# Four heads' high and low parts in one 128-row tile, the first token row by transfer, and a new order of a transformer layer with router and MLP

### Which function is being tuned?

```python
def _L0_tok_ref(x, weight, weighted_sum):
    return jnp.einsum('bhid,oi,od->bho', x, weighted_sum, weight)

# attention: 16 heads of 16 over 513 tokens (a class token comes first)
score = jnp.einsum('bhqd,bhkd->bhqk', Q, K) / jnp.sqrt(jnp.asarray(D_K, x.dtype))
score = score + mask
score = score - jnp.max(score, axis=-1, keepdims=True)
score = jnp.exp(score)
score = score / jnp.sum(score, axis=-1, keepdims=True)
out = jnp.einsum('bhqk,bhkd->bhqd', score, V)
...
# feed-forward: router over 8 experts, best two kept
logits = jnp.einsum('bsh,he->bse', x, router_w) + router_b
...
t = jnp.einsum('bsh,ehr->bser', x, w1)
t = t * mw[..., None]
mixed = jnp.einsum('bser,erf->bsf', t, w2)
h = jax.nn.gelu(mixed, approximate=False)
out = jnp.einsum('bsf,fh->bsh', h, lin2_w) + lin2_b

h = _L0_tok_ref(x, L0_tok_weight, L0_tok_weighted_sum)
h = jnp.concatenate([jnp.broadcast_to(cls_tok, (h.shape[0], 1, h.shape[2])), h], axis=1)
h = h + attention(_layernorm(h))
h = h + feed_forward(_layernorm(h))
```

### What does the change do?

- The token weights (`ws`) move from ScalarE's queue to the head of SyncE's queue, ahead of x. Row 0 of the token weight comes by a transfer of 128 rows, and TensorE spreads only rows 1 to 3.
- `parts` no longer holds high parts in one tile and low parts in another. It holds, for each half u of a 128-row tile (four heads), the high parts in rows u and the low parts in the other 64 rows. Stacking then takes one product of 128 rows in place of two of 64 rows for each half, and the class-key and router products put the columns of high and low parts side by side. Each high part and each low part is written by two instructions of 64 rows.
- The last output tile is finished by VectorE and stored from ScalarE's queue; its neighbour stays with ScalarE and SyncE.
- `parts` now shares its memory with the raw second-layer weights' neighbours, so their first split waits for the stacks. The order (WEAVE) and the number of warm-up products change.

```diff
-WARM = (7, 4)
+WARM = (6, 4, 3)
...
-    "t": [("warm", WARM[0]), ("spread",), ("warm", WARM[1])] + [("tok", pair, d) for pair, d in TOK_ORDER],
+    "W": [("warm", n) for n in WARM],
+    "p": [("spread",)],
+    "t": [("tok", pair, d) for pair, d in TOK_ORDER],
...
-ktttxttxew ttwhhttwwy tyyxklknnn enlehNtqlq qqssshNvNi simNmhvmlm QmQQhmuSQm
-miSeSuScAA cAAlMaMaaa AMaaaAaAac AMaaaaaaaa aaaMlMhaMa MaMMcaMMUa BhMhlahbMM
-aMBaBMMaBB lUBBbbbbba bBlaBbBbbb bBrBbBbBbb lbbBrbbbBr bbbbbbrbbb rrbdbrbgdr
-ggbfbfggfg fgbbffgfgg fgggfgfffg gffffff
+WWkkwwwpwy Wyxttxytxl nenhnttttl eknetNhqqq qvsNhNlssi NmmQQQmQvs SelSimMmum
+MmhAiSSmlc MhhMcAAMau AMaaMMaAMa AaaUMAacaa AaaMMahaBa aaaBMaBaMa lcMBaBhlMh
+bbbbaMMbBb aBBbUaabbB bBaBabbBBa aBlBbbbBbb babbbbbbbb bbrbhdbbrr rbldrbrbgb
+grggbfffgg bfrgffgggg fgfffggffg fgfffflf
...
-                for name, tile, picks in (("stack_k", HT + half, (K_HIGH, K_LOW)), ("stack_q", half, (Q_HIGH, Q_LOW))):
+                for name, tile, which in (("stack_k", HT + half, 1), ("stack_q", half, 0)):
                     ps, full = scores.use(pe, (name, i, part_of))
-                    for part, which in enumerate(picks):
-                        for u in range(2):
-                            ins = T.matmul(ps[:, u, 0:HALF], pick[rows_of(u), which, b, :], parts[rows_of(u), part, tile, cols],
-                                           start=(part == 0), stop=(part == 1))
+                    for u in range(2):
+                        ins = T.matmul(ps[:, u, 0:HALF], pick[:, which, u, b, :], parts[:, u, tile, cols], start=True, stop=True)
                     ins.then_inc(full, 1)
...
                 for i, t in enumerate(half_tiles(p)):
                     for j in range(HT):
-                        ins = three(ps[:, NH * i:NH * (i + 1)], ((0, kblk_hi), (0, kblk_lo), (1, kblk_hi)),
-                                    lambda a: parts[:, a, j, t * P:(t + 1) * P], lambda b: b[:, j, :], i == 0 and j == 0, j == HT - 1)
+                        for u in range(2):
+                            c = 2 * NH * i + 8 * (2 * j + u)
+                            ins = T.matmul(ps[:, c:c + 8], parts[:, u, j, t * P:(t + 1) * P], kblk[:, j, u, :, :].rearrange("p c h -> p (c h)"),
+                                           start=(i == 0 and j == 0 and u == 0), stop=True, skip_group_check=True)
...
+            sp.dma_start(ws_sb[:, :, :], wsT.rearrange("(p j) o -> p j o", j=2)).then_inc(ws_in, 16)
             for d in range(DD):
...
             def high(w):
                 ready, value, dst, _, loaded = WEIGHTS[w]
                 act.wait_ge(ready, value)
+                if w == 4:
+                    general.taken(act, ("cs", 0))
+                    general.taken(act, ("cs", 1))
+                    for i in range(PAIRS):
+                        scores.taken(act, ("stack_k", i, 1))
                 A.activation(dst, loaded, ACT.Copy).then_inc(w_hi_ready, 1)
 
-            act.dma_start(w_line[:, :, :], wrow[0:1, :, :]).then_inc(w_line_in, 16)
-            act.dma_start(ws_sb[:, :, :], wsT.rearrange("(p j) o -> p j o", j=2)).then_inc(ws_in, 16)
+            act.dma_start(w_first[:, :], wrow[:, 0, :]).then_inc(w_first_in, 16)
+            act.dma_start(w_line[:, :, :], wrow[0:1, 1:DD, :]).then_inc(w_line_in, 16)
...
-                A.activation(parts[:, 0, j, HALF * half:HALF * (half + 1)], ps[:, c0:c0 + HALF], ACT.Copy).then_inc(part_hi, 1)
+                for u in range(2):
+                    ins = A.activation(parts[rows_of(u), u, j, HALF * half:HALF * (half + 1)], ps[rows_of(u), c0:c0 + HALF], ACT.Copy)
+                ins.then_inc(part_hi, 1)
...
-                ins = V.tensor_tensor(parts[:, 1, j, cols], ps[:, c0:c0 + HALF], parts[:, 0, j, cols].bitcast(F32), ALU.subtract)
-                if has_cls(j, half):
-                    ins = V.tensor_copy(kc[:, j - HT:j - HT + 1], ps[:, 0:1])
+                for u in range(2):
+                    ins = V.tensor_tensor(parts[rows_of(1 - u), u, j, cols], ps[rows_of(u), c0:c0 + HALF], parts[rows_of(u), u, j, cols].bitcast(F32),
+                                          ALU.subtract)
+                    if has_cls(j, half):
+                        for v in range(2):
+                            ins = V.tensor_copy(kc[rows_of(v), j - HT, u:u + 1], ps[rows_of(u), 0:1])
                 ins.then_inc(free, 1)
...
+            def store(p):
+                if p:
+                    n = columns(p)
+                    dve.wait_ge(stored, HT * 16)
+                    dve.wait_ge(lin_full, 2 * HT)
+                    V.tensor_scalar(outT[:, 1, 0:n], ffn_sums[p][1][:, 0:n], lb_sb[:, 1:2], None, ALU.add).then_inc(last_ready, 1)
```

More of the change, by code:

```diff
@@ L35 @@
 ROW_M = 3 * DK
-Q_HIGH, Q_LOW, K_HIGH, K_LOW = range(4)
-BLOCKS = {Q_HIGH: (0, 1), Q_LOW: (2,), K_HIGH: (0, 2), K_LOW: (1,)}
+BLOCKS = (((0, 1), (2,)), ((0, 2), (1,)))
 QK_ORDER = (0, 2, 1, 3)
@@ L41 @@
 G_SLOTS = 3
-WARM = (7, 4)
+WARM = (6, 4, 3)
 SPLIT = (1, 2, 3)
 TOK_ORDER = ((0, 0), (1, 0), (0, 1), (0, 2), (0, 3), (1, 1), (1, 2), (1, 3))
+TOK_FIRST = [next(d for pair, d in TOK_ORDER if pair == q) for q in range(2)]
+TOK_LAST = [[d for pair, d in TOK_ORDER if pair == q][-1] for q in range(2)]
 EARLY = 8
@@ L212, in build @@
         maskq = sb("maskq", [P, P], BF16)
-        headmask = sb("headmask", [P, HT, NH])
+        headmask, heads4 = sb("headmask", [P, 2, 4]), sb("heads4", [P, 4])
         lower = sb("lower", [P, NE, NE], BF16)
-        zeros, ones, w_line = sb("zeros", [P, 512], BF16), sb("ones", [1, P]), sb("w_line", [1, DD, D])
+        zeros, ones = sb("zeros", [P, 512], BF16), sb("ones", [1, P])
+        w_first, w_line = sb("w_first", [P, D]), sb("w_line", [1, DD - 1, D])
         wo_sb = sb("wo_sb", [P, HT, D])
         w1_hi, w1_lo = sb("w1_hi", [P, HT, NE * RK], F32R), sb("w1_lo", [P, HT, NE * RK], F32R)
-        rw_sb, rw_hi, rw_lo = sb("rw_sb", [P, HT, NE]), sb("rw_hi", [P, HT, NE], F32R), sb("rw_lo", [P, HT, NE], F32R)
+        rw_sb, rw_both = sb("rw_sb", [P, HT, NE]), sb("rw_both", [P, HT, 2, NE], F32R)
         rb_sb, lb_sb = sb("rb_sb", [P, NE]), sb("lb_sb", [P, HT])
-        _, x_raw, _, w2_raw, _, lw_raw, x_hi, x_lo, wtok_hi, wtok_lo, w2_hi, w2_lo, lw_hi, lw_lo = overlay(
+        _, x_raw, _, w2_raw, _, lw_raw, parts, x_hi, x_lo, wtok_hi, wtok_lo, w2_hi, w2_lo, lw_hi, lw_lo = overlay(
             [("over_x_hi", [P, DD, 2, S], F32), ("x_raw", [P, DD, 2, S], F32)],
             [("over_w2_hi", [P, NC, F], F32), ("w2_raw", [P, NC, F], F32), ("over_lw_hi", [P, NF, D], F32), ("lw_raw", [P, NF, D], F32)],
+            [("parts", [P, 2, 4, S], F32R)],
             [("x_hi", [P, DD, 2, S], F32R), ("x_lo", [P, DD, 2, S], F32R), ("wtok_hi", [P, DD, 2, D], F32R), ("wtok_lo", [P, DD, 2, D], F32R)],
@@ L232, in build @@
              ("zT_hi", [P, HT, P + S], F32R), ("zT_lo", [P, HT, P + S], F32R)])
-        parts, pt = overlay([("parts", [P, 2, 4, S], F32R)], [("pt", [P, PT_SLOTS, 2, 512], F32)])
+        pt = sb("pt", [P, PT_SLOTS, 2, 512])
         ws_sb, at = overlay([("ws_sb", [P, 2, D], F32)], [("at", [P, NT, D], F32)])
@@ L276, in build @@
         ffn_sums = ((double[1][:, 0, :], double[1][:, 1, :]), (bank[2], bank[3]))
-        w_line_in, ws_in, cls_in, wqk_in_s, wv_in_s, w1_in_s, small_in, w2_in, lw_in = (
-            sem(n) for n in ("w_line_in", "ws_in", "cls_in", "wqk_loaded", "wv_loaded", "w1_loaded", "small_in", "w2_in", "lw_in"))
+        w_first_in, w_line_in, ws_in, cls_in, wqk_in_s, wv_in_s, w1_in_s, small_in, w2_in, lw_in = (
+            sem(n) for n in ("w_first_in", "w_line_in", "ws_in", "cls_in", "wqk_loaded", "wv_loaded", "w1_loaded", "small_in", "w2_in", "lw_in"))
         x_in = [[sem(f"x_in{d}{j}") for j in range(2 if d == 0 else 1)] for d in range(DD)]
@@ L342, in w_count, with token_row @@
             return 1 if w < 4 else 2
-        def spread_row(d):
-            return double[0][:, d // 2, D * (d % 2):D * (d % 2 + 1)]
+        def token_row(d):
+            return double[0][:, (d - 1) // 2, D * ((d - 1) % 2):D * ((d - 1) % 2 + 1)] if d else w_first[:, :]
         def by_parity(a):
@@ L383, in spread @@
                 for i in range(2):
-                    ins = T.matmul(double[0][:, i, :], ones[:, :], w_line[:, 2 * i:2 * i + 2, :].rearrange("p d o -> p (d o)"), start=True, stop=True)
+                    rows = slice(2 * i, min(2 * i + 2, DD - 1))
+                    ins = T.matmul(double[0][:, i, 0:D * (rows.stop - rows.start)], ones[:, :], w_line[:, rows, :].rearrange("p d o -> p (d o)"),
+                                   start=True, stop=True)
                 ins.then_inc(spread_full, 1)
@@ L398, in tok @@
                         ps, cols = tok_sums[pair][:, D * (t % 2):D * (t % 2 + 1)], slice(t * P, (t + 1) * P)
-                        first, last = d == 0 and j == 0 and t % 2 == 0, d == DD - 1 and j == 1
+                        first, last = d == TOK_FIRST[pair] and j == 0 and t % 2 == 0, d == TOK_LAST[pair] and j == 1
```

(50 more changed lines are left out.)

31 lines of the change are left out of this document (17 added, 14 removed).

### Where does the old version spend its time?

One profiled execution on the slowest core, in us unless ns is written; L12 is line 12 of the kernel. 1 busy time (PEld: TensorE's weight loads), 2 busy tenths in 40 slices (PEclk: granted clock), 3 DMA queues, 4 the chain that ended last, 5 costly groups with the idle time before them and its releaser, 6 DMA issues.

```text
span 174.5 us, 2927 instructions; the slowest of 8 cores (172.9 to 174.5 us)
## 1 busy us (share of the span) xinstructions
PE 153.1 (88%) x1117; PEld 115.7 (66%) x1117; DVE 91.6 (52%) x211; ACT 73.6 (42%) x136; POOL 38.5 (22%) x56
## 2 busy tenths in 40 slices
PE   7926999887999888887949999899998999999991
PEld 2305898767578575444529555566777997999991
DVE  0048965768428574558894777332142566721120
ACT  2046303354222648464011906986512247831631
POOL 6001004105000014950511141867310100000000
PEclk9999999978558999999995589999999999999998
DMA  5998000399100000000000000000000000000011
GB/s 100 300 284 250 1 4 0 77 274 340 35 0 0 4 0 8 0 2 0 4 0 4 0 4 0 4 4 4 0 4 0 0 0 4 0 0 4 7 54 62
DMA packets 4896, 8.01 MB, mean 46 GB/s; under 512 B 849, under 2 KB 3089, under 8 KB 4882
## 3 DMA queue, kind: packets, MB, share of 16 engines
q1 hardware_dynamic: 4736, 7.55, 14.8%
q10 hardware_dynamic: 146, 0.27, 0.6%
HBM read 7.23 MB, written 0.53 MB: 44 GB/s over the span
## 4 chain that ended last, share of the span: by engine, by line
PE 69%; DVE 15%; DMA 5%; ACT 5%; issue 3%; SPq 1%; POOL 0%; ACTq 0%; DVEq 0%
PE bank L363 29%; PE double L363 9%; PE bank L558 6%; DMA x_raw<-in_x 5%; PE bank L370 5%; PE double L539 4%; PE double L520 4%; PE bank L404 4%; DVE top L1119 3%; PE bank L490 3%; PE double L516 3%; DVE ks L1082 2%; PE double L444 2%; DVE z L985 1%; DVE kblk_lo L1094 1%
## 5 line engine op out<-in xcount | busy, mean ns | idle before, releaser
L1119 DVE TENSOR_REDUCE top<-double 128x2 f32<-128x768 f32 (+3 forms) x22 | 24.4, 1122 | 10.4 <-PE double L520 10.4
L892 ACT ACTIVATE pt<-double 128x1024 f32<-128x1024 f32 (+1 forms) x24 | 20.6, 882 | 10.8 <-PE double L539 10.7
L1216 DVE TENSOR_TENSOR g_lo<-g,g_hi 128x258 fp32r<-128x258 f32 (+1 forms) x16 | 6.8, 427 | 16.3 <-ACT g_hi L943 13.6
L363 PE MATMUL bank<-tT_hi,w_hi 128*128 128x258 f32 (+1 forms) x48 | 14.4, 299 | 0.0
L363 PE MATMUL bank<-tT_lo,w_hi 128*128 128x258 f32 (+1 forms) x48 | 13.6, 282 | 0.0
L363 PE MATMUL bank<-tT_hi,w_lo 128*128 128x258 f32 (+1 forms) x48 | 13.5, 281 | 0.0
L745 POOL TENSOR_TENSOR w_lo<-w_raw,w_hi 128x512 fp32r<-128x512 f32 x8 | 10.1, 1277 | 13.3 <-DVE top L1119 13.3
L790 POOL TENSOR_SCALAR_AFFINE_SELECT pt<-pt 128x512 f32<-128x512 f32 x16 | 10.1, 638 | 12.9 <-ACT pt L892 12.9
L558 PE MATMUL bank<-pt,va 128*32 128x256 f32 (+1 forms) x192 | 12.4, 362 | 0.0
L520 PE MATMUL double<-ks,qs 64*128 64x128 f32 (+3 forms) x64 | 12.2, 435 | 0.0
L725 POOL TENSOR_TENSOR rstd<-veps,minus_half 128x2 f32<-128x2 f32 (+1 forms) x6 | 3.9, 650 | 36.3 <-DVE veps L979 36.3
(11 more groups left out here) (188 smaller groups left out, 383.6 us busy)
## 6 DMA issues: line engine op xcount, KB each, us to landing
w_raw<-in_w SPq DMA_DIRECT2D x1, 2048.0 KB, 11.3
x_raw<-in_x SPq DMA_DIRECT2D x3, 512.0 KB, 8.9
lw_raw<-in_lw SPq DMA_DIRECT2D x1, 1024.0 KB, 13.7
x_raw<-in_x SPq DMA_DIRECT2D x2, 256.0 KB, 5.4
wqk_in<-in_wqk SPq DMA_DIRECT2D x1, 512.0 KB, 10.7
w_in<-in_w SPq DMA_DIRECT2D x1, 512.0 KB, 11.6
out_h<-outT SPq DMA_DIRECT2D x2, 129.0 KB, 1.9
ws_sb<-in_ws ACTq DMA_DIRECT2D x1, 256.0 KB, 6.0
```

Of the source, the lines that this page charges most:

```text
L363: ins = T.matmul(ps, lhs(a), rhs(b), start=first and i == 0, stop=last and i == len(products) - 1, skip_group_check=True)
L892: A.activation(pt[:, u % PT_SLOTS, :, 0:n], ps[:, :, 0:n], ACT.Exp, scale=DK ** -0.5).then_inc(free, 1)
L1119: V.tensor_reduce(dst, ps[:, :, 0:w * n].rearrange("p e (s n) -> p e s n", s=w), AX_X, ALU.max).then_inc(free, 1)
```

### How fast was the old version?

| what | before |
|---|---|
| device time, median of 3 | 176.79 us (176.55 to 177.42) |
| the profiled execution's own time | 176.27 us |
| its span, first to last instruction, slowest core | 174.5 us (cores: 172.9 to 174.5) |
| TensorE products, busy | 153.1 us (88%), 1117 instructions |
| VectorE, busy | 91.6 us (52%), 211 instructions |
| ScalarE, busy | 73.6 us (42%), 136 instructions |
| chain that ended last | PE 69%, DVE 15%, DMA 5%, ACT 5%, issue 3% |

### What was predicted before the run?

The prediction took TensorE, busy 88% of the span, to bound the kernel nearly everywhere. Its sum was 176.8 - 4.4 (start) - 1.0 (stacking) - 0.5 (class keys, router) + 1.8 (splits) - 0.1 (tail) = 172.6 us, range 169.8 to 176.0.

### Did it help?

Faster: a run takes 4.0% less time than it did.

The changed kernel took 172.4 us (median of 4 runs, 169.1 to 174.98) against 176.96 us (176.55 to 177.42): the ratio is 0.9596, 95% interval 0.9514 to 0.9679, so it is faster by 4.0%.

The account below looks back on a forecast made before the run.

Parts of the forecast that it names:

- the earlier start: Token weights first on VectorE: TensorE's token products start near 10.0 us, not 14.80; 4.7 us less about 0.3, 4.4 gained.
- the claim that the x parts come in time: At the start: x parts for the later token products are ready in time, since the raw products take 6.13 us.
- the 0.3 us that the sum had for the weights ahead of x: At the start: token weights ahead of x in the queue take about 0.3 us off the 4.7 us gain.
- Stacking, 1.0 gained: In stacking, 64 products become 32: up to 3.6 us of TensorE goes, much already hidden by evictions; 1 us counted.
- the doubled splits, 1.8 lost: Between projection and stacking: eight more split instructions each on ScalarE and VectorE, 3.1 and 3.4 us, partly hidden; 1.8 lost.
- Class keys, router and tail, 0.6 gained: Fewer class-key and router products give 0.5 us, the tail 0.1 us.
- The other side, a longer low clock: Rival: TensorE waits on VectorE's longer chain, low clock lasts longer, start's gain is eaten; about 178 us; slower had chance 0.09.

Follow-up runs that it names:

- filler products: Changed kernel with one product of zeros, 256 columns wide, ahead of each maximum and exponential unit of scores, 46 in all: median 177.64 us, no ratio.

### Why was the prediction right, and where it was not?

The prediction was 172.6 us with a range of 169.8 to 176.0, and 172.4 us was measured. The direction, the main cause and its size were right. That the total agrees to 0.2 us is luck: the four runs lie between 169.1 and 174.98 us, and the two on which the ratio rests took 169.1 and 170.56 us, at the lower edge of the range. The sum missed what the order behind the start brings, and the ratio says 7.1 us (4.3 for the start, 2.8 for the rest) where the sum had 4.4 for the start and 4.2 in all.

**The main cause is the earlier start: TensorE's first token products begin at 7.4 to 10.1 us instead of 13.8 to 14.8 us.** The prediction gave it 4.4 us. The new start put alone into the kernel before took the ratio to 0.9753 (0.9668 to 0.9838), 4.4 us; the changed kernel with the old start had 0.9840 (0.9776 to 0.9904) instead of 0.9596, a loss of 2.4% or 4.3 us. Both ways give about the same number, each to within 1.5 to 2 us.

The path to it was right on some cores and not on others. The prediction took the slow warm-up and broadcast durations of before, and so put the first raw product at 10.0 us, with 6.13 us of raw products behind it. Two of the eight cores did just that (9.7 and 10.1 us, raw products of 5.7 and 5.2 us). On the slowest core the broadcast took 1.55 us, the first raw product came at 7.41 us and they took 3.62 us. There the claim that the x parts come in time failed: VectorE's low parts of x held TensorE for 1.47 us. On three other cores x itself came 0.4 to 0.9 us late, near the 0.3 us that the sum had for the weights ahead of x. Stacking began 3 to 6 us earlier, core by core. The faster raw products do not show in the end: the slowest core was one of the three that had them, and with 28 instead of 11 warm-up products in the kernel before, three cores of one die had fast raw products, though up to 3 us later, and still took 172.3 to 175.0 us.

**Stacking, 1.0 gained, and the doubled splits, 1.8 lost.** The sum had 0.8 us of loss. In the old order the new layout alone measured 3.9% slower, 6.9 us; in the new order it costs nothing measurable (0.9675 without it, 0.9596 with it, intervals overlapping). The durations were right (a half of 64 rows takes 422 and 380 ns, as one of 128 rows did). The step that failed is the one from instructions to time: eight more instructions on each of two engines sit one behind another ahead of the first stacks, and with the class-key copies they held TensorE for 1.27 and 1.68 us at a time in the old order, where its idle time ahead of the stacks rose from 2.4 to 6.8 us. What they cost depends on what surrounds them; the order is the likely reason, which no run shows by itself. The 1.0 us gained did not come either: 32 products of 128 rows kept TensorE busy as long as 64 of 64 rows (7.0 to 8.3 us over the cores against 6.7 to 7.2).

**The order behind the start: no term at all.** The changed kernel without its start is still 1.6% faster than before (0.9840, 0.9776 to 0.9904), 2.8 us for order, layout, memory place and tail together; the order alone was not run. The last product of the maxima came at 90.0 to 97.4 us, not at 104.7 to 107.3, on average 12 us earlier, of which about 4.4 are the start's (the new start alone: 99.6 to 103.5). Of the rest, some 3 us are work put in another place, not time saved. At the last output projection product the changed kernel was 11 us ahead, but it had 312 products of TensorE left where the kernel before had 286. By the pace of that stretch (0.13 us for each product) these 26 cost an estimated 3 us, and the end came 8 us earlier on an average core.

**Class keys, router and tail, 0.6 gained.** Router and class keys were not run alone. The tail measured more than 0.1: from the last product's end to the end of the span 3.6 us before (170.93 to 174.5) and 3.0 us after (165.85 to 168.8) on the slowest cores, 3.7 and 3.3 us on average over the cores.

**The other side, a longer low clock, came true and was not enough.** The prediction's way to about 178 us was that the start's gain is eaten by later waits and a longer low clock. From 52 to 94 us the granted clock was 0.51 on the slowest core (0.72 on the fastest) where it had been 0.93 to 0.95. It is there with the old start too (0.58 to 0.76 over the cores) and with the old layout (0.52 to 0.69), but not with the new start alone (0.79 to 0.91). So it does not come with the start, as the prediction feared, nor with the layout, but with what these kernels share: the new order of the middle part, the tail and the new place of `parts` in memory, of which the order is the likely one. With filler products six cores of one execution left it early or never fell into it and finished in 157.8 to 160.9 us, while two stayed in it and took 170.6 and 172.8 us. Over all executions the fillers brought no gain: the slowest core took 177.6 us in the median. Between a core that stayed in it and one that left it early, about 12 us go with this stretch; that is what the change left to be had.

### What carries over to other kernels?

Ask of the first stage which engine's queue holds back its first product, and let what it needs come first there: here that was the gain that two runs from opposite sides agree on, 4.4 and 4.3 us. More warm-up products without an earlier begin gave nothing. An instruction of 64 rows took as long as one of 128 rows (422 and 380 ns against 425 and 385), so splitting by rows doubled the cost, and whether that reaches the end depends on the kernel around it: measure a layout in the order that it will live in (+6.9 us in one, nothing in the other). A milestone in the middle that comes 12 us earlier is not 12 us saved when the order has moved work behind it: count what is left. On 8 cores read the clock of each core: the time is that of the core which stays longest at the low clock.

### What did the runs show of the hardware that was not expected?

- The low clock was not the same on all cores. With filler products the same program at the same place left it early on one core (granted clock 0.97 from 60 to 94 us on core 7) and stayed at 0.50 on another (core 3), 158 against 173 us. Ahead of the fall TensorE was neither idle nor slow by the record: on the changed kernel's core 0 it was busy 6.87 of the 8 us from 44 to 52 us, with 50 products at a granted clock of 1.00, and the clock fell at 52.6 us and stayed low for 41 us, in which TensorE was busy 98% of the time.
- More warm-up products were followed by a granted clock of 0.81 on two cores, from 20 to 179 us outside their low stretches, and by 188.7 us in place of 177.5.
- The full clock came at 4.8 us on one core and at 13.9 us on another of the same execution, though TensorE had streamed without a wait from 1.24 us on the second: its raw products took 532 ns on average against 379.
- The granted clock reads 1.00 ahead of a core's first record, while products there ran slower (566 ns against 379 ns).
